# Moving the neighbour search out of a body's first slots, and the mixing's large steps and store to later slots

**Profiler page.** How to read it: one execution, slowest core, us unless ns; L and a number is a source line. 1 busy time by engine, 2 the same in 40 slices (tenths; PEclk the granted TensorE clock), 3 DMA queues, 4 the chain that set the end, 5 groups by cost and what they waited for, 6 DMA issues and landing times. The chain is left out here.

```text
span 3987.9 us, 46980 instructions
## 1 busy us (share of the span) xinstructions
PE 2905.5 (73%) x14469; PEld 1744.2 (44%) x14488; DVE 2499.9 (63%) x7269; ACT 1506.0 (38%) x2960; POOL 1008.7 (25%) x868
## 2 busy tenths in 40 slices
PE   0055588877887688868887788768887898798334
PEld 0033435454455345544554445434554455454223
DVE  6546657756675747765775667574775365554688
ACT  0413234542454235523453245423452355255111
POOL 5434231213212411223111322240221000100455
PEclk9977789988998688979998889869897999799556
DMA  5544333224321513133222333150412020200220
GB/s 117 85 64 91 86 48 71 51 45 86 67 54 18 107 21 96 26 88 49 69 49 63 69 67 56 29 103 12 98 27 59 16 69 12 64 17 16 53 63 21
DMA packets 176536, 229.51 MB, mean 58 GB/s; under 512 B 41084, under 2 KB 132778, under 8 KB 176234
## 3 DMA queue, kind: packets, MB, share of 16 engines
q1 hardware_dynamic: 140256, 173.10, 15.7%
q0 software_dynamic: 23168, 47.49, 12.5%
q10 hardware_dynamic: 12810, 5.38, 0.5%
HBM read 137.76 MB, written 25.17 MB: 41 GB/s over the span
## 5 line engine op out<-in xcount | busy, mean ns | idle before, releaser
L1156 ACT ACTIVATE probs<-pc 128x512 f32<-128x512 f32 (+3 forms) x1536 | 736.3, 492 | 1237.9 <-PE acc L1022 621.6
L799 POOL DMA_INDIRECT feats<-table,idx x684 | 675.4, 987 | 1667.7 <-DVE agg L1463 1200.7
L1520 DVE CUSTOM_DVE_ANT_0 ring_m<-ring_m,mask_max 128x128 f32<-128x128 f32 (+3 forms) x1024 | 498.7, 498 | 555.2 <-PE ring_m L966 541.3
L1006 PE MATMUL pc<-qs,ks 128*128 128x512 f32 (+3 forms) x1536 | 685.5, 454 | 108.9 <-ACT qs L1133 80.8
L966 PE MATMUL ring_m<-ks,qs 96*128 96x512 f32 (+3 forms) x1536 | 630.1, 443 | 140.4 <-issue 62.1
L1022 PE MATMUL acc<-probs,values 128*64 128x512 f32 (+3 forms) x3072 | 623.8, 530 | 0.0
L1524 DVE TENSOR_REDUCE mrow<-ring_m 128x1 f32<-128x512 f32 x512 | 351.0, 686 | 258.2 <-PE ring_m L966 244.4
L1006 PEld LDWEIGHTS pc<-qs,ks 128*128 128x128 f32 x1536 | 304.9, 199 | 355.9 <-ACT probs L1156 173.1
L966 PEld LDWEIGHTS ring_m<-ks,qs 96*128 96x128 f32 x1536 | 329.3, 221 | 225.0 <-DVE mrow L1520 91.5
L832 POOL TENSOR_TENSOR outs<-outs,pad 128x1024 f32<-128x1024 f32 x32 | 68.1, 2129 | 998.4 <-DVE outs L1555 998.2
L1022 PEld LDWEIGHTS acc<-probs,values 128*64 128x64 f32 x3072 | 197.7, 144 | 275.4 <-issue 229.4
(11 more groups left out here) (282 smaller groups left out, 4543.5 us busy)
## 6 DMA issues: line engine op xcount, KB each, us to landing
adj<-in_adj SPq DMA_DIRECT2D x128, 512.0 KB, 4.8
qs<-parts_h SPq DMA_DIRECT2D x192, 128.0 KB
qs<-probs SPq DMA_DIRECT2D x96, 128.0 KB
qs<-parts_l SPq DMA_DIRECT2D x96, 128.0 KB
feats<-table,idx POOLq DMA_INDIRECT x684, 5.2
x_d<-x SPq DMA_DIRECT2D x16, 512.0 KB, 3.9
ks<-parts_h SPq DMA_DIRECT2D x64, 128.0 KB, 2.5
x<-in_x SPq DMA_DIRECT2D x9, 512.0 KB, 5.0
```

What stands on the lines that cost most here:

```text
L799: nc.gpsimd.indirect_dma_start((feats_odd if odd else feats)[h][:, slot - h * HALF[0], :], None, table[0:TROWS, :] if opening else table[: ...
L1006: last = nc.tensor.matmul(pc[k % 2][:, 0:w], ks[:, n, cols(j)], qs[p // 2 % 2][:, n, s0:s0 + w], start=True, stop=not own)
L1156: nc.scalar.activation(probs[k % PROBS][:, 0:w], pc[k % 2][:, 0:w], ACT.Exp, scale=SCALE).then_inc(pr_ready, 1)
L1520: nc.vector.tensor_tensor_reduce(out=src[:, 0:w], in0=src[:, 0:w], in1=mask_max[:, HALF_N - w:], scale=1.0, scalar=-3.4e38, op0=ALU.add, o ...
```

**Old kernel.**

| what | value |
|---|---|
| time, median of three | 3999.62 us (3984.62 to 4007.04) |
| profiled execution: its time, its span | 3989.55 us, 3987.9 us |
| PE busy | 2905.5 us (73%) |
| DVE busy | 2499.9 us (63%) |
| ACT busy | 1506.0 us (38%) |
| POOL busy | 1008.7 us (25%) |
| DMA queue q1, share of 16 engines | 15.7% |

**Reference program.**

```python
# layer 1
scores = jnp.where(mask, -jnp.arange(N), -inf)
vals, idx = jax.lax.top_k(scores, 25)
agg = jnp.where(valid, x[idx], -inf).max(axis=2)
# layer 4
sx = einsum('bsh,ndh->bnsd', x, hl_w) + hl_b
q, k, v = einsum(sx, wq), einsum(sx, wk), einsum(sx, wv)
att = softmax(einsum('bnesd,bntd->bnest', q, k) * d ** 0.5 + causal)
out = einsum('bnest,bntd->bnesd', att, v)
gs = softmax(einsum('bnsf,nef->bnse', out, gate_w) + gate_b)
mixed = einsum('bnsed,bnse->bnsd', out, gs)
```

**Patch.** Three constants and one argument are new. The search units are laid from slot 12 on (`len(PROJECTIONS)` is 12) instead of slot 0; they end where they did. The mixing's steps 5 to 8 (two weightings and two additions over 128x1024) go from slots 2, 3, 4 and 7 to slots 8 to 11. SyncE issues the store of the mixed tile in slot 16 instead of slot 8. The instructions themselves and their number stay as they are.

```diff
-MIX_AT = [0, 0, 1, 1, 1, 2, 3, 4, 7]
+MIX_AT = [0, 0, 1, 1, 1, 8, 9, 10, 11]
 SHIFTED, WEIGHTED, MIXED = 2, 5, len(MIX_AT)
-MIX_EXP, MIX_WEIGH, MIX_STORE = 1, 2, 8
+MIX_EXP, MIX_WEIGH, MIX_STORE = 1, 2, 16
...
 FIRST = lay(first_units(), 3, SLOTS_ALL)
-SEARCH = lay(search_units(), 0, SLOTS_ALL - 24)
+SEARCH = lay(search_units(), len(PROJECTIONS), SLOTS_ALL - 24)
```

**After the run.** The edit cost 1.4% of the run time.

The kernel with the change takes 4052.03 us (4038.55 to 4059.37), the kernel before 3995.08 us beside it: 1.0138 times, 95% interval 1.0094 to 1.0182, so 57 us slower. The profiled execution after has a span of 4057.3 us against 3987.9 us, 69.4 us more.

The account below looks back on a forecast made before the run. It took VectorE to pace the row maxima, with slack in the attention steps. Five bodies at about 1 us and two at about 5 us gave 15 us off 3999.6: 3984 us, range 3950 to 4018.

Parts of the forecast that it names:

- 10 - 5 - 4 - 2: Body with search and mixing: 10 us earlier maxima, less 5 adjacency wait, 4 search among maxima, 2 attention; called 1 us shorter.
- The gain in the head: Ahead of the row maxima: adjacency wait and mixing between the splits taken away, so the maxima could start about 10 us earlier.
- The two bodies without a search: Bodies with no search to give time back: about 5 us shorter each, 10 us together.
- The wait for the adjacency load: Ahead of the first maximum: first adjacency load queued behind the stacks, its wait of 4 to 5 us comes again.
- The search among the maxima: Row maxima: two extra rounds (about 5 us) and 2.86 us of issue come in, some 9 us of search leaves; charged 4.
- The body without mixing: One body of the kernel, counted as gaining nothing in the sum.
- The attention steps: Some 9 us of search displaced into them, where VectorE has slack (541.3 us of waits for TensorE's maxima); charged 2 us.
- The strongest case on the other side: Adjacency load back in full behind 3 MB of stacks, heavier search holding maxima 8 us per body: about 4025 us; slower, chance 0.20.

**Why the prediction was wrong.**

The forecast was about 15 us faster; the kernel became 57 us slower (1.0138 times, 1.0094 to 1.0182). In each body projections come first, then 24 row maxima, then the attention steps, with the search of a later batch beside them.

**The main cause.** The search's first tile was moved from the projections, where VectorE has idle time until the stacked keys and queries have landed, to the row maxima, which VectorE paces. With the search's later begin alone the kernel took 4081.94 against 3994.32 us, 88 us slower; with the mixing's move alone 3968.21 us, 26 us faster. In the change the stretch from the first row maximum to the first softmax tile grew from 31.2 to 46.4 us in the mean of six bodies, 91 us in all; shorter heads (from the end of the attention before to the first row maximum) gave 40 of that back (6.7 each), the attention steps took 10, and the block ahead of the first attention cost 12.7 more.

**The sum has a slip.** I put a body at 10 - 5 - 4 - 2 and called that 1 us shorter; it is 1 us longer. With the sign right the five bodies lose 5 us and the forecast is about 5 us faster, still far from what came.

**The gain in the head: right in kind, too large.** I reckoned that the row maxima would start 10 us earlier, with the wait for the adjacency tile and the mixing out of the way. They started 6.7 us earlier, counted from the end of the attention before. Both parts of the change have a share in it: the mixing moved alone shortened this way by 4.3 us and the search moved alone by 4.4 us, 2.3 of them ahead of the first projection copy. That is little for the 11.3 us of VectorE's work that the search took out: until the stacks have landed VectorE has time for it. The wait that I took for the gain, 4.80 us, was also read in one body; over the six it was 1.72 to 5.43 us, 3.4 in the mean. The two bodies without a search, reckoned at 5 us each, gave 4 us together.

**The wait for the adjacency load: right, a little low.** I expected it to come back behind the stacks with 4 to 5 us; it came with 6.0 us. With that load issued at the body's start again, all else of the change kept, the stretch of the maxima fell from 46.4 to 40.6 us. VectorE works strictly in order: it stood idle ahead of the search's first pass over that tile while three finished maxima lay in all the buffers, and TensorE could not go on. The Trainium skill says the same ("TensorE: Matmul & The Clock Gate", section "Architectural detail: the array is 16× 32×32, not 1× 128×128"): VectorE's queue is strictly first in, first out. The trace agrees: the three maxima began at 1374.90 us and took 1.09 us, and VectorE read the first at 1382.02.

**The search among the maxima: the step that failed.** I named its price, 5 us for two extra rounds of the search and 2.86 us of register loads, and then charged 4 us net, because some 9 us of other search work would leave the stretch for it. That was a sum of busy times. The work that left was 6.6 us, in pieces of at most 1.2 us, and had cost only 3 us there: a body without any search takes 28.1 us for the stretch, one with those pieces 31.2. Three maxima in flight would explain why the rest did not show; their number was not varied. What came in is two blocks that they don't hide: 1.98 us of register loads, and four instructions of 1.2 us back to back, at which TensorE stood still for 3.07 and 6.03 us. With the loads early, moving just the plan (the register loads and the few instructions ahead of them) and the rounds behind the maxima took the stretch from 40.6 to 32.3 us: 8.3 us, about the price first named. So the give-back was 15.2 us in all (5.8 for the wait, 8.3 for the two blocks, 1.1 for the rest), where I had 8 to 9 for the wait and the search together. The body without mixing, at nothing in the sum, lost 14 us in its maxima as well.

For the register loads the Trainium skill has a figure ("DMA: Bandwidth & Descriptors", section "Latency and other measured facts"): a floor of about 600 ns for one `tensor_load`. The plan loads three values; by that page they would take 1.8 us (an estimate). The trace has less for the loads themselves: the three took 0.32, 0.31 and 0.30 us, and the 1.98 us of idleness holds a register operation of about 0.19 us and an assertion behind each as well.

**The attention steps: right for this change, for a reason that does not carry far.** I charged 2 us per body for the search work pushed into them and took VectorE's waits for TensorE as slack; the change measured 1.6. But with the whole search laid behind the maxima the stretch of the maxima fell to 28.3 us and the attention grew by 13.0 us over before, and the kernel took 4002.73 us, no faster than before. Taking the search out of the maxima is thus no cure; of the places tried the head is the cheapest.

**What I left out.** Ahead of the first attention stands a block with the first layers and a search but no attention. With the search from the first row maximum on it became 12.7 us longer (first projection copy at 454.4 us before, 467.1 with the change, 467.2 with the search's move alone). With the mixing's move alone, which does not touch this block, the copy came at 448.1 us, so single executions scatter by some 6 us; 12.7 is more than that. With the search laid still later, behind the maxima, it came at 454.9, so it is not the later begin as such; by which unit was not tried. The strongest case on the other side, as I wrote it, was this mechanism at 8 us per body and 4025 us; it was 10 us per body plus that block.

**Open.** With the adjacency loads back at the body's start (4039.59 us), and with the plan and the rounds behind the maxima as well (4046.43 us), the maxima shrank as expected, by 35 and by 50 us more in all, but the medians moved by only -12 and +7 us, because the attention steps grew by 14 and 36 us with more time at the lower level of TensorE's granted clock. Whether moved work causes that is not settled, and so it is not shown that mending these two costs would win back the time of the kernel.

**What to carry to other kernels.**

Before moving work out of a stretch, ask what ends that stretch: here it was in the main transfers, so taking 11.3 us of VectorE's work away bought 4.4 us, and the same work cost far more where VectorE hands buffers back to TensorE. In such a stretch count the longest block in program order against the buffers in flight, not the sum of busy times: pieces of at most 1.2 us cost half of their length with three buffers, a block of 5 us or a wait of 6 us cost all of it. And bundle less: one half of this change was worth 20 to 26 us, the other cost 88.

**What the runs showed of the hardware that was not expected.**

The mixing's large steps run faster apart from GpSimd's half of the same mixing. Before, where both worked on `outs` at once, VectorE's instruction of line 1578 took 1.93 us in the median and that of line 1580 2.24 us; after, begun when GpSimd was done, 1.22 us each, and GpSimd itself was faster. With the search's move alone, where the two still worked at once, line 1580 took 2.87 us; with the mixing's alone 1.23 (first the trace before, then after, minimum/median/maximum in ns, and GpSimd's timeline of each):

```profile
L1578 DVE TENSOR_TENSOR outs<-outs,gl x16: 1224/1929/2871, 879.9 to 3697.7; 128x1024 f32<-128x1024 f32 x16
...
878.89 4.87 POOL L825 TENSOR_TENSOR outs<-outs,gl 128x1024 f32<-128x1024 f32 x2 [17.36 <-DVE gl L1575]
```

```profile
L1578 DVE TENSOR_TENSOR outs<-outs,gl x16: 1212/1224/2866, 921.8 to 3767.3; 128x1024 f32<-128x1024 f32 x16
...
1349.75 3.89 POOL L825 TENSOR_TENSOR outs<-outs,gl 128x1024 f32<-128x1024 f32 x2 [16.07 <-DVE gl L1575]
```

In the trace before, the durations read as turns and not as sharing: VectorE's first instruction of line 1578 began at 879.87 us while GpSimd's first was running, that one ended at 880.86, and VectorE's ended at 881.94, 1.1 us later, about what it takes alone.

And the same 1554 matmuls of an attention took 337 to 350 us before, longer where the clock granted to them was lower: 0.96 of full speed in the shortest, 0.91 in the longest.

```profile
939.70:1276.80 337.10, 292.09 (x1554) 171.10 (x1555) 217.81 (x648) 162.09 (x321) 74.63 (x72) 0.96 0.28 50
...
1363.60:1713.50 349.90, 306.22 (x1554) 175.51 (x1554) 218.39 (x648) 162.19 (x321) 73.49 (x72) 0.91 0.27 48
```

Over six bodies such differences make tens of us, which may be why runs of one kernel here range over 3953 to 4012 us and single stretches tell more than the whole.
